# Output projection of a transformer block spread over three tiles and four engines, with its weights loaded during attention

## What was changed

- wo is loaded by GpSimd during attention, into the buffer B1all, which no longer holds x3T; x3T has a buffer of its own.
- bo is split into three bf16 parts in the first stage, and added by a matmul with three rows of ones inside the accumulation of the projection.
- There are four PSUM tiles for the product, two for each of two token tiles. The stage is spread over three token tiles: while tile t is projected and its first statistics are taken, tile t-1 gets its residual sum and its second statistics, and tile t-2 is quantised.
- GpSimd computes scale and bias of both normalisations (with pow in place of ScalarE's square root), ScalarE applies them. The DVE takes the statistics, straight from PSUM in the first case, adds the residual in front of the second statistics, and quantises.
- The diagonal matrices of the convolution are no longer loaded, but built by the DVE at the start of the feed-forward stage.
- The two buffers of the quantised hidden activations, H2q, lie in B1all.

```diff
@@ -91,10 +92,13 @@
     bqs = alloc("bqs", [128, NC], F32)
     bks = alloc("bks", [128, NC], F32)
     bvB = alloc("bvB", [128, D], F32, side="right")
-    boB = alloc("boB", [128, D], F32, side="right")
+    bo3 = alloc("bo3", [3, D], BF16, side="right")
+    ones3 = alloc("ones3", [3, 128], BF16, side="right")
     bvrow = alloc("bvrow", [1, D], F32, side="right")
     borow = alloc("borow", [1, D], F32, side="right")
+    bopart = [alloc(f"bopart_{i}", [1, D], BF16, side="right") for i in range(3)]
     cbs = alloc("cbs", [128, HCH], F32)
+    cws = alloc("cws", [128, 3 * HCH], F32)
     maskneg = alloc("sb_maskneg", [128, 256], BF16)
     padcnt = alloc("sb_padcnt", [128, 2], F32)
     iden = alloc("sb_iden", [128, 128], BF16)
...
@@ -146,13 +150,13 @@
         def _(e):
             e.memset(epsc[:], EPS)
             e.memset(onesf[:], 1.0)
+            e.memset(ones3[:], 1.0)
             e.memset(mhalf[:], -0.5)
 
-    B1all = alloc("B1all", [128, NC * (T + 2)], BF16)
+    B1all = alloc("B1all", [128, NC * T], BF16)
     B1 = [B1all[:, c * T:(c + 1) * T] for c in range(NC)]
     B1r3 = B1all[:, 0:NC * T].rearrange("p (c t) -> p c t", t=T)
-    x3T = B1all.ap().rearrange("p (c t) -> p c t", t=T + 2)
     QT = [alloc(f"QT{c}", [128, T], BF16) for c in range(NC)]
     KT = [alloc(f"KT{c}", [128, T], BF16) for c in range(NC)]
     VA = [alloc(f"VA{j}", [128, H * 65], BF16) for j in range(NJ)]
...
@@ -179,14 +184,15 @@
                     e.wait_ge(ln1_out, t - 1)
                 e.dma_start(out=xin[t % 2][:], in_=dx[t * 128:(t + 1) * 128, :]
                             ).then_inc(xin_in[t % 2], 16)
+            e.wait_ge(bias_out, 1)
+            for i in range(3):
+                e.dma_start(out=bo3[i:i + 1, :], in_=bopart[i][:, :]).then_inc(bias_rows, 16)
+            e.wait_ge(bias_rows, 48)
 
         @blk.tensor
         def _(e):
-            for i, src in enumerate((bvrow, bvrow, borow, borow)):
-                if i >= 2:
-                    e.wait_ge(bias_out, i - 1)
-                off = (i % 2) * 512
-                e.matmul(pbc[i % 2][:, :], ones128[:, :], src[0:1, off:off + 512],
+            for i in range(2):
+                e.matmul(pbc[i][:, :], ones128[:, :], bvrow[0:1, i * 512:(i + 1) * 512],
                          start=True, stop=True).then_inc(bias_mm, 1)
             for t in range(NT):
                 e.wait_ge(ln1_out, t + 1)
@@ -201,10 +207,17 @@
         def _(e):
             for j in range(NJ):
                 e.memset(VA[j].ap().rearrange("p (h c) -> p h c", c=65)[:, :, 64:65], 1.0)
-            for i, dst in enumerate((bvB, bvB, boB, boB)):
-                off = (i % 2) * 512
+            for i in range(2):
                 e.wait_ge(bias_mm, i + 1)
-                e.tensor_copy(dst[:, off:off + 512], pbc[i % 2][:, :]).then_inc(bias_out, 1)
+                e.tensor_copy(bvB[:, i * 512:(i + 1) * 512], pbc[i][:, :])
+            for i in range(3):
+                n = dve.inc(e.tensor_copy(bopart[i][:, :], borow[:, :]))
+                e.wait_ge(dve.sem, n)
+                if i < 2:
+                    n = dve.inc(e.tensor_tensor(borow[:, :], borow[:, :], bopart[i][:, :],
+                                                ALU.subtract))
+                    e.wait_ge(dve.sem, n)
+            e.engine_nop().then_inc(bias_out, 1)
             for t in range(NT):
                 e.wait_ge(xin_in[t % 2], 16 * (t // 2 + 1))
                 if t >= 1:
...
@@ -409,6 +422,8 @@
          "wstage_0", "wstage_1", "pq_0", "pq_1", "pq_2", "pq_3", "pms")
 
+    wosb = [B1all[:, c * D:(c + 1) * D] for c in range(NC)]
+    wo_in = sem("wo_in")
     B2 = [alloc(f"B2_{t}", [128, D], BF16, side="right") for t in range(NT)]
     NEX = 8
     expm = [alloc(f"expm_{i}", [128, 384], BF16) for i in range(NEX)]
@@ -507,6 +522,12 @@
                     if step >= 1:
                         av(step - 1, p)
 
+        @blk.gpsimd
+        def _(e):
+            for c in range(NC):
+                e.dma_start(out=wosb[c], in_=dw["wo"][c * 128:(c + 1) * 128, :]
+                            ).then_inc(wo_in, 16)
+
         @blk.scalar
         def _(e):
             for n in range(4 * NSTEP):
@@ -576,58 +597,54 @@
          *[f"psc_{i}" for i in range(4)], *[f"pod_{i}" for i in range(4)])
 
+    x3Tall = alloc("x3Tall", [128, NC * (T + 2)], BF16)
+    x3T = x3Tall.ap().rearrange("p (c t) -> p c t", t=T + 2)
     w1r = alloc("w1r", [128, NC * DH], F8)
     w2r = alloc("w2r", [128, HCH * D], F8)
-    diag = alloc("diag", [128, 3 * HCH * 128], BF16)
-    wosb = [alloc(f"wo_{c}", [128, D], BF16) for c in range(NC)]
     oT = [alloc(f"oT_{i}", [128, D], BF16) for i in range(2)]
-    attn = alloc("attn", [128, D], F32)
+    an = alloc("an", [128, D], F32)
     xre = [alloc(f"xre_{i}", [128, D], F32) for i in range(3)]
+    x3f = [alloc(f"x3f_{i}", [128, D], F32) for i in range(2)]
     q16 = alloc("q16", [128, D], I16)
     x3q = [alloc(f"x3q_{i}", [128, D], BF16) for i in range(2)]
-    sxc = alloc("sxc", [128, 1], F32)
-    sxic = alloc("sxic", [128, 1], F32)
-    ptrO = [alloc(f"ptrO_{i}", [128, 1024], BF16, "psum") for i in range(2)]
+    sxc = alloc("sxc", [128, 3], F32)
+    lst = [alloc(f"lst_{i}", [128, 12], F32) for i in range(4)]
+    lag = [alloc(f"lag_{i}", [128, 5], F32) for i in range(4)]
+    ptrO = alloc("ptrO", [128, 1024], BF16, "psum")
     ptrX = [alloc(f"ptrX_{i}", [128, 1024], BF16, "psum") for i in range(2)]
-    po4 = [alloc(f"po4_{i}", [128, 512], F32, "psum") for i in range(2)]
-
-    wo_in = sem("wo_in")
+    po4 = [alloc(f"po4_{i}", [128, 512], F32, "psum") for i in range(4)]
+
     xre_in = [sem(f"xre_in{i}") for i in range(3)]
     o_tr = sem("o_tr")
     o_ev = sem("o_ev")
     o_mm = sem("o_mm")
-    o_bias = sem("o_bias")
+    o_norm = sem("o_norm")
     ln_var = sem("ln_var")
-    ln_std = sem("ln_std")
+    ln_ab = sem("ln_ab")
     x2_done = sem("x2_done")
+    x2_norm = sem("x2_norm")
     x2_out = [sem(f"x2_out{i}") for i in range(3)]
     x3q_done = sem("x3q_done")
     x3_tr = sem("x3_tr")
     x3_ev = sem("x3_ev")
     w1_in = sem("w1_in")
     w2_in = sem("w2_in")
-    diag_in = sem("diag_in")
+
+    def first_norm(t):
+
+        return max(2 * t, 1)
+
+    def second_norm(t):
+        return min(2 * t + 3, 2 * NT)
 
     with nc.Block() as blk:
...
         @blk.sync
         def _(e):
             for t in range(NT):
                 if t >= 3:
                     e.wait_ge(x2_out[t % 3], 16 * (t // 3))
-                    e.wait_ge(x3q_done, t - 2)
+                    e.wait_ge(x2_norm, t - 2)
                 e.dma_start(out=xre[t % 3][:], in_=dx[t * 128:(t + 1) * 128, :]
                             ).then_inc(xre_in[t % 3], 16)
                 o = (t % 8) * DH
@@ -638,6 +655,28 @@
 
         @blk.tensor
         def _(e):
+            def o_transpose(t):
+                if t >= 1:
+                    e.wait_ge(o_ev, t)
+                for c in range(NC):
+                    ins = e.transpose(ptrO[:, c * 128:(c + 1) * 128],
+                                      B2[t][:, c * 128:(c + 1) * 128], iden[:])
+                ins.then_inc(o_tr, 1)
+
+            def o_project(t):
+                e.wait_ge(o_ev, t + 1)
+                if t >= 2:
+                    e.wait_ge(o_norm, 2 * (t - 1))
+                for ofs in range(2):
+                    out = po4[2 * (t % 2) + ofs][:, :]
+                    for c in range(NC):
+                        e.matmul(out, oT[t % 2][:, c * 128:(c + 1) * 128],
+                                 wosb[c][:, ofs * 512:(ofs + 1) * 512],
+                                 start=(c == 0), stop=False)
+                    ins = e.matmul(out, ones3[:, :], bo3[:, ofs * 512:(ofs + 1) * 512],
+                                   start=False, stop=True)
+                    ins.then_inc(o_mm, 1)
+
             def x3_transpose(t):
                 e.wait_ge(x3q_done, t + 1)
                 if t >= 2:
@@ -647,119 +686,163 @@
                                       x3q[t % 2][:, c * 128:(c + 1) * 128], iden[:])
                 ins.then_inc(x3_tr, 1)
 
+            o_transpose(0)
+            e.wait_ge(wo_in, 16 * NC)
             for t in range(NT):
+                if t + 1 < NT:
+                    o_transpose(t + 1)
+                o_project(t)
+                if t >= 3:
+                    x3_transpose(t - 3)
+            for t in range(NT - 3, NT):
+                x3_transpose(t)
+
+        @blk.scalar
+        def _(e):
+            def o_evict(t):
+                e.wait_ge(o_tr, t + 1)
                 if t >= 2:
...
+                    e.wait_ge(o_mm, 2 * (t - 1))
+                e.copy(oT[t % 2][:, :], ptrO[:, :]).then_inc(o_ev, 1)
+
+            def norm1(t):
+                e.wait_ge(ln_ab, first_norm(t))
+                if t >= 1:
+                    e.wait_ge(x2_done, t)
                 for ofs in range(2):
...
+                    e.activation(out=an[:, ofs * 512:(ofs + 1) * 512],
```

(189 more changed lines are left out.)

1 line of the change is left out of this document (removed).

## What the kernel has to compute

```python
# x: (8, 2048, 1024), one sequence of 2048 tokens per core
# _L0_attn_ref: windowed attention, 16 heads, blocks of 128 queries against 384 keys,
#   followed by the output projection   return out @ wo + bo
# _L0_ffn_ref: bit_linear(h, w1), depthwise conv1d over tokens (3 taps), silu, bit_linear(h, w2)
def act_quant(x):
    scale = 127.0 / jnp.clip(jnp.max(jnp.abs(x), axis=-1, keepdims=True), 1e-05)
    return jnp.clip(jnp.round(x * scale), -128, 127) / scale

x = x + _layernorm(_L0_attn_ref(_layernorm(x, axis=-1), ...), axis=-1)
x = x + _layernorm(_L0_ffn_ref(_layernorm(x, axis=-1), ...), axis=-1)
```

## Where the time went without the edit

| | |
|---|---|
| time, median of 3 | 1391.74 us (1386.59 to 1391.9) |
| profiled execution: its own time / span of its slowest core | 1386.7 us / 1385.2 us |
| busy share of the span, TensorE / DVE / ScalarE / GpSimd | 71% / 53% / 36% / 6% |
| TensorE, DVE busy in 600 to 640 us of the span (within the output projection) | 19.03, 30.06 us of 40 |
| ScalarE, GpSimd busy there | 7.27, 1.59 us of 40 |
| granted TensorE clock, share of busy DMA there | 0.74, 0.31 |
| the same two in 390 to 520 us (attention) | 0.80, 0.82 |
| first matmul of the output projection, first of the feed-forward | 561.57 us, 793.32 us |

### One profiled run, no edit

One profiled execution on the slowest core, in us unless ns is written; L12 is line 12 of the kernel. 1 busy time (PEld: TensorE's weight loads), 2 busy tenths in 40 slices (PEclk: granted clock), 3 DMA queues, 4 the chain that ended last, 5 costly groups with the idle time before them and its releaser, 6 DMA issues. The chain is left out here.

```text
span 1385.2 us, 20747 instructions; the slowest of 8 cores (1366.1 to 1385.2 us)
## 1 busy us (share of the span) xinstructions
PE 979.6 (71%) x6546; PEld 600.4 (43%) x6546; DVE 731.9 (53%) x1084; ACT 493.7 (36%) x971; POOL 89.3 (6%) x167
## 2 busy tenths in 40 slices
PE   3209999900578882354434397999999999999986
PEld 1204444400344551121212285757575757575742
DVE  4623337954466773577777625353636363636360
ACT  1303331000567773111111173626262535353511
POOL 0020100000000001000000000111101010101013
PEclk9999999955677786677776698999999999999998
DMA  3468674055688887823233100000000000000001
GB/s 94 139 147 203 175 191 120 0 163 170 188 229 235 248 264 179 161 80 106 84 107 84 31 2 1 17 31 10 30 9 31 17 24 24 24 24 24 24 23 54
DMA packets 49951, 130.53 MB, mean 94 GB/s; under 512 B 6451, under 2 KB 14900, under 8 KB 49718
## 3 DMA queue, kind: packets, MB, share of 16 engines
q1 hardware_dynamic: 42502, 113.37, 26.8%
q0 software_dynamic: 7344, 15.83, 6.8%
HBM read 119.84 MB, written 20.97 MB: 102 GB/s over the span
## 5 line engine op out<-in xcount | busy, mean ns | idle before, releaser
L829 PE MATMUL pA<-B1all,w1r 128*128 128x258 bf16 x2048 | 269.6, 274 | 1.7 <-PEq L611 1.7
L854 PE MATMUL pM<-w2r,H2q 128*128 128x512 fp8e4 x1024 | 252.0, 381 | 6.6 <-ACT out L924 3.9
L829 PEld LDWEIGHTS pA<-B1all,w1r 128*128 128x128 fp8e4 x2048 | 199.8, 98 | 33.3 <-issue 2.8
L664 PE MATMUL po<-wo,oT 128*128 128x512 bf16 x256 | 85.7, 508 | 144.8 <-ACT oT L684 117.8
L914 ACT ACTIVATE H<-pC,cbs,mwc 128x256 f32<-128x256 f32 x256 | 145.5, 568 | 84.6 <-PE pC L841 84.2
L975 DVE TENSOR_REDUCE amx<-H 128x256 f32<-128x2560 f32 (+1 forms) x24 | 80.9, 3370 | 156.6 <-ACT H L914 155.2
L907 ACT CAST Ab<-pA 128x258 bf16<-128x258 f32 x256 | 96.5, 377 | 186.8 <-PE pA L829 186.1
L340 DVE TENSOR_REDUCE wsum<-wstage 128x1 f32<-128x1024 f32 x64 | 78.0, 1220 | 135.1 <-DMA wstage<-w1t 87.5
L520 ACT ACTIVATE expm<-psc,negC 128x384 bf16<-128x384 f32 (+1 forms) x256 | 127.2, 567 | 48.0 <-PE psc L477 26.2
L854 PEld LDWEIGHTS pM<-w2r,H2q 128*128 128x128 bf16 x1024 | 99.6, 98 | 95.1 <-issue 11.1
L301 PE MATMUL pq<-B1all,wsb 128*128 128x512 bf16 x512 | 113.0, 384 | 27.2 <-DMA wsb<-wq 27.2
(11 more groups left out here) (122 smaller groups left out, 861.3 us busy)
## 6 DMA issues: line engine op xcount, KB each, us to landing
wstage<-w1t SPq DMA_DIRECT2D x64, 512.0 KB, 5.5
wstage<-w2t SPq DMA_DIRECT2D x64, 512.0 KB, 4.3
xin<-x SPq DMA_DIRECT2D x16, 512.0 KB, 3.8
xre<-x SPq DMA_DIRECT2D x16, 512.0 KB, 4.0
out<-out SPq DMA_DIRECT2D x32, 256.0 KB, 2.0
w1tern<-tern SPq DMA_DIRECT2D x32, 128.0 KB, 4.8
w2tern<-tern SPq DMA_DIRECT2D x32, 128.0 KB, 3.9
w1r<-w1tern SPq DMA_DIRECT2D x8, 512.0 KB, 5.0
```

The lines of the kernel that those rows point to most:

```text
L664: ins = e.matmul(po4[ofs][:, :], oT[t % 2][:, c * 128:(c + 1) * 128], wosb[c][:, ofs * 512:(ofs + 1) * 512], start=(c == 0), stop=(c == NC ...
L829: ins = e.matmul(pA[n % 2][:, 0:258], w1r[:, d * DH + c * 128:d * DH + (c + 1) * 128], x3T[:, d, s * TS:s * TS + 258], start=(d == 0), sto ...
L854: ins = e.matmul(pM[n % 3][:, :], H2q[sm % 2][:, c * 256 + tsl * 128:c * 256 + tsl * 128 + 128], w2r[:, c * D + ofs * 512:c * D + (ofs + 1 ...
```

## Timing with the edit

The kernel now needs 6.9% less time.

The changed kernel takes 1295.26 us (median of four), against 1391.82 us before, measured beside it. The ratio is 0.9315, 95% interval 0.9281 to 0.9349. One of the four executions of each kernel fell into a slower state of the chip (1342.67 us, where the cores of one die had a lower granted clock, and 1419.38 us); the ratio and the times of the experiments leave such executions out. The profiled execution took 1295.84 us, with a span of 1294.3 us on its slowest core (before: 1386.7 and 1385.2 us).

A forecast was written before the change was run, and what follows sets the result against it. The prediction took the DVE to bound the kernel where the change acts. It summed 70 us (projection) + 27 (wo wait) - 6 (attention) - 2 (bias split) = 89 us less, 1303 us, between 1280 and 1332 us.

The forecast's parts named there:

- The DVE bounds the kernel here: Output projection: the DVE sets the time of one tile, 13.85 us, before the change.
- 6.2 us of DVE work and waits go, 7.7 us stay, 0.8 us of hand-overs come on top, a tile takes 8.5 us: Output projection, per tile: 6.2 us leave the DVE, 7.7 us stay, hand-overs through POOL and ScalarE add 0.8: 8.5 us.
- the case in which the hand-overs aren't hidden: Projection: ring DVE, POOL, ScalarE, DVE not overlapped, about 14.5 us a tile; with wo delaying attention, about 1410 us; slower 0.02.
- 70 us from the stage, fill and drain included: Output projection: 80 us saved over the tiles, about 10 us returned by the deeper pipeline, so 70 us less.
- Fifteen periods fewer by 5.35 us: Output projection: fifteen tile periods each shorten by 5.35 us, giving 80 us.
- The longer fill and drain: Output projection: the deeper pipeline's start and end return about 10 us of the saving.
- 27 us from the wait for wo: Start of the output projection: the 27 us wait for wo goes, because the load runs under attention.
- 6 us of cost in attention: Attention: the DVE already waits 43 us for its stores; 4 MB more should cost about 6 us.
- the same queues: Attention: the wo load was said to share queues with the DVE's stores, costing about 6 us.
- 2 us for splitting the bias: Start of the kernel: splitting the bias into three parts costs the DVE about 2 us.
- Nothing for the diagonals built on the DVE: Before the convolutions: diagonals built on the DVE run ahead of them and cost nothing.

## Looking back

### Why the prediction was right

The forecast was 1303 us within 1280 to 1332 us; the time is 1295.26 us, 0.9315 of before (0.9281 to 0.9349). The main cause is the output projection, whose matmuls used to span 214.7 us and now span 128.4 us (means of the cores). Two things together shortened it: the DVE's own work fell from 10.5 to 6.8 us a tile, and the spread over three token tiles keeps the DVE busy with other tiles while GpSimd and ScalarE do what left it. With the work divided as in the change, but one tile finished before the next, the stretch from the first matmul to the feed-forward took 231.1 us, against 230.3 us before the change and 148.9 us after it.

Step by step:

- **"The DVE bounds the kernel here": nearly right for the kernel before, but taking work off the DVE was not enough.** In a tile of 13.85 us the DVE worked 10.46 us, lost 1.4 us in gaps between its own instructions and waited only 2.0 us for TensorE and ScalarE. With the normalisations, the bias additions and the roots off it but no spread, it worked 6.91 us and waited 6.2 us for ScalarE in a tile of 13.88 us, and the whole kernel took 1382.98 us against 1388.1 us, less than the early load of wo alone is worth. The Trainium skill (Perfetto Trace Analysis, Identifying the Most-Contended Engine) takes the engine with the highest occupancy as the one to work on first. That names the DVE, rightly, but its work taken off by itself did not pay in this case's runs. The same page's advice to look at what ends the gaps on the engine (Optimization Strategy) fits the kernel without the spread, where each normalisation that left the DVE came back as a wait of about 3 us.
- **6.2 us of DVE work and waits go, 7.7 us stay, 0.8 us of hand-overs come on top, a tile takes 8.5 us: right in size.** The DVE now spends 6.8 us on work and 0.8 us in gaps, 7.6 us for the 7.7; the 1.0 us that it waits beside that is for TensorE's product, not for the hand-overs through GpSimd and ScalarE, so that TensorE does not fit quite so freely below the DVE as was said. The subtraction is sound only where the rest is hidden behind other tiles, which the sum took for granted; the prediction named the case in which the hand-overs aren't hidden, at about 14.5 us a tile, as its way to a slower kernel. One tile at a time gave 13.89 us. That they are hidden here is shown from the other side too: with both normalisations put back on the DVE and the spread kept, the projection took 152.5 us instead of 128.4 us, and the DVE was busy 35.8 us of 40. The Trainium skill (Perfetto Trace Analysis, Optimizing Scalar/DVE Operations) says that moving work to ScalarE may make sense if the DVE is saturated; the runs agree with the condition, as the move of the normalisations was worth 24.1 + 6.5 us with the spread, and without the spread the whole new division of work was worth nothing (231.1 against 230.3 us).
- **70 us from the stage, fill and drain included: it was 81.4 us** (86.3 less in the projection, 4.9 more behind it). This is the largest term that was mis-sized, and two parts of it were. Fifteen periods fewer by 5.35 us were to give 80 us; a period fell by 5.68 us (13.97 to 8.29), which makes 85 us. The longer fill and drain were to give back 10 us; what is left between 85.2 and 81.4 is 3.8 us.
- **27 us from the wait for wo: it was 20.8 us.** The gap between attention and projection is 8.8 us, not zero: behind the barrier come the transposes of the first tile, ScalarE's table load (1.28 us) and its first eviction, which used to run while wo was waited for.
- **6 us of cost in attention: it was 10.7 us.** With wo loaded late again and all else kept, attention went from 181.7 back to 169.2 us, and the DVE's wait for its own stores from 54.7 to 43.3 us. That the DVE waits longer for its stores was right, the size too small, and "the same queues" was not so: GpSimd issues the loads of wo, SyncE the ternary stores, on another queue. All told the early load is worth about 11 us (1306.43 us without it, the mean span 10.6 us longer), not the 21 us that the prediction's terms make.
- **2 us for splitting the bias: 1.8 us** up to the first Q matmul, which the scatter of the cores (102.5 to 108.2 us in one execution) hardly lets one tell from nothing. **Nothing for the diagonals built on the DVE:** the feed-forward takes 590.1 us instead of 591.8 us.
- **The V matmuls take 3.3 us longer** in the mean, which no term foresaw. The stretch scatters from 55.1 to 60.9 us over the cores before the change and from 56.0 to 64.2 us after it, and its mean was 57.8 to 60.3 us in the four other kernels with the same V stage; whether the change has a part in it stays open.

The mean span fell by 89.3 us, which is 81.4 + 20.8 - 10.7 - 1.8 and small terms, where the forecast had 70 + 27 - 6 - 2 = 89. The stage gave 11 us more and the early load 11 us less than forecast; that the sum comes out to the microsecond is luck. The medians lie 96.6 us apart, more than the 90.9 us by which the slowest cores' spans differ in the profiled executions: the profiled execution of the kernel before, at 1386.7 us, was faster than its median.

What bounds the projection now is mostly the DVE, at 30.3 to 32.5 us of 40, with some time lost to TensorE. Without the two bias matmuls, 0.77 us a tile on TensorE, the stretch got 4.7 us shorter, where a pure TensorE bound would have given about 12 us; the whole kernel did not change measurably. How much of the remaining waits is order on ScalarE, which evicts the transposed tile behind the normalisations of older tiles, was not tried. Nor was the spread with the old division of work: since the DVE waited only 2.0 us a tile for other engines there, an estimate from that row is at most 30 us for fifteen tiles, far less than the 81.4 us of both together.

### What to carry to other kernels

Work taken off the busiest engine is worth nothing if that engine then waits for it: here 3.6 us less DVE work a tile became 4.2 us more waiting. Ask what the engine does while another one handles the moved work. If the answer is nothing, interleave independent tiles as well, and only then count what moving work is worth. With the new division of work given, the spread was worth about 82 us (76.6 in the projection, 5.6 behind it); with the spread given, the move of the normalisations 31 us. A load moved into a stage whose own DMA is already waited for is not free: price it by that stage's waits, here 12.5 us for wo's 4 MB in f32.

### What the runs showed of the hardware

GpSimd computes each tile's scale and bias with operations on one column, one element per partition. They last longer when a DVE operation of certain kinds runs beside them. With the DVE's 0.76 us quantisation beside it, the last of them took 0.71 us instead of 0.26 us (changed kernel):

```profile
611.86 0.26 POOL L754 TENSOR_SCALAR lag<-lag 128x1 f32<-128x1 f32 x1 [0.17 <-POOL lag L752]
...
613.09 0.76 DVE L812 TENSOR_SCALAR q<-x3f,sxc 128x1024 int16<-128x1024 f32 x1
...
613.26 0.71 POOL L754 TENSOR_SCALAR lag<-lag 128x1 f32<-128x1 f32 x1 [0.17 <-POOL lag L752]
```

and with the DVE's normalisation beside it, the pow took 1.03 us instead of 0.55 us (kernel with both normalisations on the DVE):

```profile
641.77 1.03 POOL L730 TENSOR_TENSOR lag<-lag,mhalf 128x1 f32<-128x1 f32 x1
...
641.95 0.81 DVE L783 TENSOR_SCALAR x3f<-xre,lag 128x1024 f32<-128x1024 f32 x1
...
642.87 1.22 DVE L802 TENSOR_REDUCE sxc<-x3f 128x1 f32<-128x1024 f32 x1
...
643.66 0.55 POOL L730 TENSOR_TENSOR lag<-lag,mhalf 128x1 f32<-128x1 f32 x1
```

Beside the reduction of 1.22 us the same pow took 0.55 us. Both long ones end right behind the DVE's operation (613.97 behind 613.85 us, 642.80 behind 642.76 us). In the kernel that finishes one tile before the next, where no DVE operation runs beside them, all 256 of the last operations on the eight cores took 0.26 to 0.27 us. The Trainium skill (SBUF — State Buffer, Who interferes with whom) says that DVE and GpSimd share a pair of ports that `tensor_scalar` can hold in its fast modes while `tensor_reduce` does not; the rows agree, though they don't show the mode of the DVE's operation.

Of TensorE's clock: in the slow tile shown under the result, the first eight matmuls of 512 columns behind idle times of 2.33 and 2.02 us, with 0.61 us of transposes between them, took 3.20 us; the granted clock was 0.50 there (609.8 to 613.2 us), the lower of its two levels (1.2 GHz). The next eight, with no wait before them, took 1.90 us at a granted clock of 1.00 (2.4 GHz), and in the next tile, behind a wait of 0.54 us, the first eight took 1.89 us. The slow tile's matmuls thus took 1.3 us longer, and the DVE waited for their product.
